# Signing the first sign matrix during attention, two chunks of the first sign layer ahead of the second, and no barrier between the stages

## What was changed

- GpSimd loads the first sign matrix in 16 pieces during the score part of attention; ScalarE signs each and stores the fp8 signs to HBM (`s1_h`).
- During the eight strips GpSimd loads the same matrix again, in its own orientation (`w1N`), 8 pieces, and VectorE adds up its absolute values, four reductions per strip.
- `stage_ffn` loads the finished signs (4 MB) after strip 6 and runs `layer1` of chunks 0 and 1 before `layer2` of chunk 0; there are two buffers of `h`. The second sign matrix is loaded, signed (in 32 pieces) and added up during those two.
- The barrier is gone; single waits stand in its place. SBUF and PSUM are laid out anew.

```diff
@@ stage_attn, GpSimd, per stored half of a score block
+                    for p in range(2):
+                        c = (n - 3 - 3 * p) // 6
+                        if n == 6 * c + 3 + 3 * p and 0 <= c < 8:
+                            if c >= 2:
+                                gpsimd.wait_ge(act_s, 2 * (c - 2) + p + 1)
+                            gpsimd.dma_start(out=w1s[c % 2][:, p * 2048:(p + 1) * 2048],
+                                             in_=d["d_w1T"][:, (2 * c + p) * 2048:(2 * c + p + 1) * 2048]).then_inc(ld_s[c % 2][p], 16)
...
+        def load_n(c):
+            if c:
+                gpsimd.wait_ge(dve_a, 4 * c)
+            gpsimd.dma_start(out=w1n[:], in_=d["d_w1N"][:, c * 4096:(c + 1) * 4096]).then_inc(ld_n, 16)
@@ stage_attn, ScalarE
+        def sign1(c, p):
+            scalar.wait_ge(ld_s[c % 2][p], 16 * (c // 2 + 1))
+            if c:
+                scalar.wait_ge(st_s[p], 16 * c)
+            scalar.activation(out=sg[:, p * 2048:(p + 1) * 2048], in_=w1s[c % 2][:, p * 2048:(p + 1) * 2048],
+                              func=AF.Sign, saturate=False).then_inc(act_s, 1)
+
+        def keep_s(c, p):
+            scalar.wait_ge(act_s, 2 * c + p + 1)
+            scalar.dma_start(out=s1_dram[c][:, p * 1024:(p + 1) * 1024], in_=sg.bitcast(BF16)[:, p * 1024:(p + 1) * 1024]).then_inc(st_s[p], 16)
@@ stage_attn, VectorE
+        def size1(c, jj):
+            vector.wait_ge(ld_n, 16 * (c + 1))
+            vector.tensor_reduce(out=a1[:, 4 * c + jj:4 * c + jj + 1], in_=w1n[:, jj * 1024:(jj + 1) * 1024], op=ALU.add,
+                                 axis=AX.X, apply_absolute_value=True).then_inc(dve_a, 1)
@@ stage_ffn, SyncE
+        sync.wait_ge(att["pe_c"], 4 * (NCH - 1))
+        for c in range(8):
+            sync.dma_start(out=sw1.bitcast(BF16)[:, c * 2048:(c + 1) * 2048], in_=s1_dram[c]).then_inc(ld_s1[c], 16)
@@ stage_ffn, GpSimd
-        for c in range(16):
+        gpsimd.wait_ge(att["pe_c"], NTT)
+        for c in range(8):
             if c >= 4:
-                gpsimd.wait_ge(act_s, c - 3)
...
+                gpsimd.wait_ge(act_s, 4 * (c - 3))
+                gpsimd.wait_ge(dve_2, c - 3)
+            gpsimd.dma_start(out=wst[:, (c % 4) * 4096:(c % 4 + 1) * 4096].rearrange("p (j n) -> p j n", j=4),
+                             in_=d["d_w2T"].rearrange("(j p) n -> p j n", p=128)[:, 4 * c:4 * c + 4, :]).then_inc(ld_w2[c], 16)
@@ stage_ffn, TensorE
+        layer1(0)
+        layer1(1)
+        tensor.wait_ge(ld_c, 32)
+        layer2(0)
+        layer2(1)
+        for q in range(2, NCH):
+            layer1(q)
+            layer2(q)
@@ stage_ffn, ScalarE
+        for r in range(2 * NTT):
+            gelu(r // NTT, r % NTT)
+            for j in range(NTT):
+                if r == 8 + 7 * j // 4:
+                    sign2(j)
@@ build
-        barrier(ctx)
```

More of the change, by code:

```diff
@@ L142, in __init__ @@
         self.t = {}
[L143 to L164, removed]
 def _sb(a, b):
@@ L276, in stage_attn @@
     gp_0, gp_band, gp_b, gp_z, gp_zp = sem("gp_0"), sem("gp_band"), sem("gp_b"), sem("gp_z"), sem("gp_zp")
+    ld_s = [[sem("ld_s%d%d" % (b, p)) for p in range(2)] for b in range(2)]
+    st_s = [sem("st_s%d" % p) for p in range(2)]
+    ld_n, act_s, dve_a, dve_a1 = sem("ld_n"), sem("act_s"), sem("dve_a"), sem("dve_a1")
     N_C = 3
@@ L284, in stage_attn, with e_half @@
     n_half = 2 * _sb(7, 7) + 2
+    def e_half(a, q, r):
+        return 2 * _sb(a, q) + r // 2
     def bands(a, b, r):
@@ L396, in pool_prog @@
                                      in_=est[:, (n % 4) * 1024:(n % 4 + 1) * 1024]).then_inc(st_e[n % 4], 16)
+                    for p in range(2):
[5 more added lines that the diff above has]
+                                             in_=d["d_w1T"][:, (2 * c + p) * 2048:(2 * c + p + 1) * 2048]).then_inc(ld_s[c % 2][p], 16)
+                    if q == NCH - 1 and a == 0 and h == 0:
+                        for p in range(2):
+                            gpsimd.wait_ge(st_s[p], 16 * 8)
                     if q == NCH - 1:
@@ L440, in pool_prog @@
             for _, kind, n in sorted(order):
-                if kind == 0:
+                if kind == 3:
+                    load_n(s)
+                elif kind == 0:
                     total(s + 1, n)
@@ L677, in act_prog @@
                         copy_tf(4 * q + n)
+                    if r % 2 == 1:
+                        at_half = e_half(a, q, r)
+                        for c in range(8):
+                            for p in range(2):
+                                if at_half == 6 * c + 12 + p:
+                                    keep_s(c, p)
+                            for p in range(2):
+                                if at_half == 6 * c + 11 + p:
+                                    sign1(c, p)
                     if q == NCH - 1:
@@ L877, in dve_prog @@
                 order.append((8 * (r + 1) + 0.5, 1, r))
+            for jj in range(4):
+                order.append((3 * jj + 13.0, 3, jj))
             for _, kind, n in sorted(order):
-                if kind == 1:
+                if kind == 3:
+                    size1(s, n)
+                elif kind == 1:
                     rows(4 * s + n)
@@ L886, in dve_prog @@
                 spread(s + 2)
+            if s == NCH - 1:
+                vector.wait_ge(dve_a, 4 * NCH)
+                vector.tensor_scalar(out=a1[:], in0=a1[:], scalar1=1.0 / D, scalar2=None, op0=ALU.mult).then_inc(dve_a1, 1)
             rows(4 * s + 3)
@@ L910, in place_fg @@
     at("sinu", NKT * 512, BF16, 120 * K)
[L911 to L914, removed]
+    at("xn", 2 * NKT * 512, BF16, 160 * K)
+    at("rr", 2 * NKT * 512, BF16, 0)
+    at("vv", NKT * 512, BF16, 16 * K)
+    at("sums", 2 * 1024, F32, 24 * K)
     at("xo", 4 * D, F32, 176 * K)
@@ L918, in place_fg @@
     at("dec", 2 * 512, BF16, 200 * K)
[L920 to L923, removed]
+    at("ang", 2048, F32, 32 * K)
+    at("turn", 2048, F32, 40 * K)
+    at("turni", 2048, I32, 48 * K)
+    at("iota", 512, F32, 56 * K)
     off = 205 * K + 256
@@ L956, in at @@
         return nc.alloc_sbuf_tensor_at("ff_" + name, [128, cols], dtype, offset=base + off)
[L959 to L963, removed]
+    hCs = [at("hC%d" % b, NTT * 512, BF16, 32 * b * K) for b in range(2)]
+    sw2 = at("sw2", NTT * 1024, F8, 64 * K)
+    wst = at("wst", 4 * 4096, BF16, 96 * K)
+    sw1 = at("sw1", NKT * T, F8, 128 * K)
+    xc = at("xc", 2 * NKT * 512, BF16, 160 * K)
     xo = at("xo", 4 * D, F32, 176 * K)
@@ L967, in stage_ffn, with hC @@
     xs = at("xs", 2 * D, BF16, 200 * K)
[L968 to L971, removed]
+    ones = at("ones", 128, F32, 204 * K)
+    b1 = at("b1", NTT, F32, 207 * K + 384)
+    ident = at("ident", 128, BF16, 207 * K + 512)
     st = at("st", 2 * 16, F32, 204 * K + 1024)
     epsc = at("epsc", 2, F32, 204 * K + 1152)
-    sum1 = at("sum1", 2 * 512, F32, 200 * K)
     sum2 = at("sum2", D, F32, 196 * K)
-    assert base + 205 * K + 192 <= nc.sbuf_usable_end - 32
+    assert base + 207 * K + 768 <= nc.sbuf_usable_end - 32
+    att = ctx.at
+    a1, at_st_o, at_dve_o = att["a1"], att["st_o"], att["dve_o"]
+    def hC(q):
+        return hCs[q == 1]
     def sem(name):
@@ L1018, in load_xn1 @@
                            in_=xn1_out[:, :, q * 512:(q + 1) * 512]).then_inc(fg_ldxn[q], 16)
-        load_xc(0)
         sync.dma_start(out=ident[:], in_=d["d_ident"]).then_inc(ld_c, 16)
         sync.dma_start(out=b1[:], in_=d["d_b1_col"]).then_inc(ld_c, 16)
-        load_xc(1)
+        sync.wait_ge(att["st_xT"], 16 * NCH)
+        sync.wait_ge(att["pe_t"], 2 * _n_turned(NCH))
+        load_xc(0)
+        for p in range(2):
+            sync.wait_ge(att["st_s"][p], 16 * 8)
+        sync.wait_ge(att["pe_c"], 4 * (NCH - 1))
+        for c in range(8):
+            sync.dma_start(out=sw1.bitcast(BF16)[:, c * 2048:(c + 1) * 2048], in_=s1_dram[c]).then_inc(ld_s1[c], 16)
+        sync.wait_ge(att["dve_a"], 4 * NCH)
+        sync.wait_ge(att["gp_z"], _n_plain(NCH))
         for i in range(4):
             load_x(i)
+        sync.wait_ge(att["gp_b"], NTT)
+        load_xc(1)
+        sync.wait_ge(pe_h, NTT)
+        load_xc(2)
+        sync.wait_ge(pe_h, 2 * NTT)
+        load_xc(3)
         for i in range(NTT + 1):
@@ L1041, in sync_prog @@
                     sync.dma_start(out=fg["need"][:], in_=d["d_need"]).then_inc(fg_const, 16)
-                    sync.wait_ge(act_s, 16)
+                if i == 8:
+                    sync.wait_ge(pe_o, 8)
                     sync.dma_start(out=iota[:], in_=d["d_iota512_row"][0:1, :].partition_broadcast(128)).then_inc(fg_iota, 16)
-                if i % 4 == 0 and 1 <= i // 4 < NCH - 1:
-                    sync.wait_ge(pe_h, NTT * (i // 4))
-                    load_xc(i // 4 + 1)
+                if i % 4 == 0 and 2 <= i // 4 < NCH - 2:
+                    sync.wait_ge(pe_h, NTT * (i // 4 + 1))
+                    load_xc(i // 4 + 2)
                 if i == 4 * (NCH - 1):
```

(111 more changed lines are left out.)

64 lines of the change are left out of this document (30 added, 34 removed).

## The computation

```python
x = x + _L0_attn_ref(xn, W, b) + _L0_ffn_ref(xn, w1, b1, w2, b2)   # xn: layernorm of x, 4096 x 1024 per core

def _binarize(w):
    alpha = mean(abs(w), axis=1, keepdims=True)
    return alpha * sign(w)

# _L0_ffn_ref; w1 is 4096 x 1024, w2 is 1024 x 4096
h   = gelu(xn @ _binarize(w1).T + b1)
out = h @ _binarize(w2).T + b2
```

## The kernel as it stood

| what | value |
|---|---|
| time, median of 3 | 2739.72 us (2736.5 to 2855.2) |
| time of the profiled execution | 2738.1 us |
| span of the profiled execution, slowest of 8 cores | 2736.6 us |
| spans of all cores | 2719.7 to 2736.6 us |
| TensorE, VectorE, ScalarE, GpSimd busy | 92%, 46%, 27%, 17% |
| HBM over the span | 215.00 MB read, 104.86 MB written |

### Profiler output for the unedited kernel

One profiled execution on the slowest core, in us unless ns is written; L12 is line 12 of the kernel. 1 busy time (PEld: TensorE's weight loads), 2 busy tenths in 40 slices (PEclk: granted clock), 3 DMA queues, 4 the chain that ended last, 5 costly groups with the idle time before them and its releaser, 6 DMA issues.

```text
span 2736.6 us, 33628 instructions; the slowest of 8 cores (2719.7 to 2736.6 us)
## 1 busy us (share of the span) xinstructions
PE 2526.2 (92%) x12400; PEld 1178.8 (43%) x12400; DVE 1247.9 (46%) x1390; ACT 742.3 (27%) x1053; POOL 477.0 (17%) x511
## 2 busy tenths in 40 slices
PE   6999987999998848299999999999998999999999
PEld 3554443554444323044444444444443444444444
DVE  5656644233434216932241203112059766766662
ACT  2443344323322106413332141231411211122111
POOL 1111111346677710000000000000002112211100
PEclk9999998999999979599999999999999999999999
DMA  7444345656655268440216112021370122011210
GB/s 187 164 168 154 131 155 173 215 181 213 214 189 180 82 152 127 68 108 10 93 26 128 47 47 93 28 66 47 70 172 9 70 77 78 24 62 70 77 62 31
DMA packets 137121, 290.59 MB, mean 106 GB/s; under 512 B 41088, under 2 KB 82432, under 8 KB 128768
## 3 DMA queue, kind: packets, MB, share of 16 engines
q1 hardware_dynamic: 92224, 185.14, 20.6%
q0 software_dynamic: 44736, 103.30, 14.8%
HBM read 215.00 MB, written 104.86 MB: 117 GB/s over the span
## 4 chain that ended last, share of the span: by engine, by line
PE 75%; DMA 7%; DVE 6%; POOL 4%; issue 4%; ACT 2%; DVEq 0%; POOLq 0%; ACTq 0%; SPq 0%
PE ff_ph L1119 16%; PE ff_po L1134 14%; PE at_fe L532 9%; PE fg_ps L1493 8%; PE at_fe L567 7%; DMA at_xr<-x 4%; PE fg_po L1531 4%; PE fg_pm L1531 4%; PE at_fe L518 4%; PE fg_ps L1469 3%; PE fg_pm L1538 2%; PE fg_po L1538 2%; DVE ff_a L1241 2%; POOL at_zp L370 1%; DMA ff_wst<-w1T 1%
## 5 line engine op out<-in xcount | busy, mean ns | idle before, releaser
L1134 PE MATMUL ff_po<-ff_sw,ff_hC 128*128 128x512 fp8e4 x2048 | 459.8, 386 | 51.0 <-ACT ff_sw L1203 51.0
L567 PE MATMUL at_fe<-at_fT,at_aT 128*128 128x512 bf16 x2048 | 460.8, 385 | 12.1 <-DVE at_xr L825 6.3
L1119 PE MATMUL ff_ph<-ff_xc,ff_sw 128*128 128x512 bf16 x2048 | 452.1, 382 | 20.2 <-ACT ff_hC L1165 17.0
L1134 PEld LDWEIGHTS ff_po<-ff_sw,ff_hC 128*128 128x128 bf16 x2048 | 201.2, 99 | 298.6 <-issue 69.3
L1119 PEld LDWEIGHTS ff_ph<-ff_xc,ff_sw 128*128 128x128 fp8e4 x2048 | 200.3, 99 | 265.7 <-issue 34.1
L567 PEld LDWEIGHTS at_fe<-at_fT,at_aT 128*128 128x128 bf16 x2048 | 201.0, 99 | 251.9 <-issue 28.3
L532 PE MATMUL at_fe<-at_fC 128*128 128x512 bf16 x1152 | 265.1, 387 | 2.0 <-ACT at_fC L668 1.0
L1165 ACT ACTIVATE ff_hC<-ff_ph,ff_b,ff_a 128x512 bf16<-128x512 f32 x256 | 197.3, 776 | 227.4 <-PE ff_ph L1119 227.3
L1493 PE MATMUL fg_ps<-fg_xn,fg_win 128*128 128x512 bf16 x1024 | 230.1, 379 | 0.1
L1565 ACT ACTIVATE fg_acts<-fg_ps,fg_binc 128x512 bf16<-128x512 f32 x128 | 87.0, 687 | 454.6 <-DVE fg_dec L1649 448.0
L1270 DVE RECIPROCAL ff_st<-ff_st 128x1 f32<-128x1 f32 x32 | 5.2, 164 | 392.1 <-ACT ff_st L1171 392.1
(11 more groups left out here) (148 smaller groups left out, 2525.3 us busy)
## 6 DMA issues: line engine op xcount, KB each, us to landing
at_ein<-e_h SPq DMA_DIRECT2D x64, 1024.0 KB, 6.8
e_h<-at_est POOLq DMA_DIRECT2D x72, 512.0 KB, 3.2
at_xt<-x SPq DMA_DIRECT2D x32, 512.0 KB, 6.5
at_xr<-x POOLq DMA_DIRECT2D x32, 512.0 KB, 6.9
x1p_h<-at_xr POOLq DMA_DIRECT2D x32, 512.0 KB, 3.1
ff_xo<-x1p_h SPq DMA_DIRECT2D x32, 512.0 KB, 4.7
x_h<-ff_xo SPq DMA_DIRECT2D x32, 512.0 KB, 2.8
fg_xo<-x_h SPq DMA_DIRECT2D x32, 512.0 KB, 6.0
```

What stands on the lines that cost most here:

```text
L567: ins = tensor.matmul(pfe[i % 2][:, n * 512:(n + 1) * 512], aT[s % 2][:, t * 2048 + b * 512 + r * 128:t * 2048 + b * 512 + (r + 1) * 128], ...
L1119: ins = tensor.matmul(ph[r % 2][:], sw1[:, k * T + j * 128:k * T + (j + 1) * 128], xc[:, (q % 2) * 4096 + k * 512:(q % 2) * 4096 + (k + 1) ...
L1134: ins = tensor.matmul(po[i % 2][:, n * 512:(n + 1) * 512], hC[:, j * 512 + s * 128:j * 512 + (s + 1) * 128], sw2[:, j * 1024 + n * 512:j * ...
```

## On the chip

New time over old: 0.9538, so faster.

The changed kernel took 2609.95, 2613.74 and 2613.9 us; the kernel before, on the same chip, 2736.5 and 2739.72 us. The ratio is 0.9538, with a 95% interval of 0.9522 to 0.9553. Times the 2738.1 us of the profiled execution before, that is 2611.6 us, some 126 us less.

What follows compares the result with a forecast made beforehand. The prediction took the kernel, where the change acts, to be bound by TensorE waiting for prepared sign weights. 2739.7 us less 124 lost, plus 5 for a stall and 10 for attention, gave 2631 us, range 2612 to 2662.

Steps and rivals of the forecast that it cites:

- The stretch behind attention: From attention's last product to the first row of layer 2: 194.3 us, of which 124 us were lost and would go.
- 70 us of undisturbed products: Between attention and the first row's end: 320 products of both sign layers at 0.22 us each.
- A stall of 5 us: TensorE behind attention: a gap of some 5 us when ScalarE meets the second matrix's first piece before it has landed.
- 10 us that it did not work out: In attention: 10 us added for the moved 16 signs on ScalarE, 32 reductions on VectorE and the loads.
- the loads of x that the row additions wait for: Attention's strips: row additions already wait for GpSimd (167.3 us), and it for loads of x (127.5 us); TensorE hardly feels it.
- the rest of the kernel: Behind the first row of layer 2: the forecast's sum has no term for it.
- The slower kernel: Moved loads, 16 MB, hold up score stores and loads of x, about 142 us felt in full: 2758 us; slower, chance 0.01.
- the rest of the lost time: Behind attention: what the 35.0 and 51.0 us leave of 124 us, put to Gelu waits, barrier and a 0.70 clock.

## Looking back

### Why the forecast was right in kind and too small

**The main cause of the 126 us** is that TensorE no longer waits for the preparation of the sign matrices. From attention's end to the end of the first row of layer 2 it waited 51.0 us for signs of the second matrix and 35.0 us for the first sum, and by these rows of the kernel before another 16.5 us (0.6 of it behind that row):
```profile
PE ff_ph L1119 <- ACT ff_hC L1165: 13.3, 8, 7.0
PE ff_ph L1119 <- ACT ff_sw L1155: 3.2, 1, 3.2
```
That is some 102 of 194.3 us; in the changed kernel 0.3 us of such waits are left. The other 92 us held work that took 69.5 us in the changed kernel; products between two waits ran at about half speed before:
```profile
1156.64 1.87 PE L1134 MATMUL ff_po<-ff_sw,ff_hC 128*128 128x512 fp8e4 x4 [6.67 <-ACT ff_sw L1203]
```
These took 0.47 us each, 512 products of layer 1 in the changed kernel 110.67 us, 0.22 each.

**How far the parts of the change go** is a budget: VectorE needs some 8.7 us for each piece (one reduction took 7.2 us), and what TensorE has to do before it needs the last sums is the cover. The table sets the time from attention's end to the end of VectorE's last sum against the work of TensorE up to the end of the first row of layer 2 (55.3 us for a chunk of layer 1, 14 for the row). Its rows are the changed kernel, and that kernel with layer 2 of chunk 0 put back before layer 1 of chunk 1, with the preparation of the first matrix put back behind attention, and with both:

| kernel | pieces behind attention | last sum after attention, us | cover, us | uncovered, us | less 12 us of attention | measured against the change |
|---|---|---|---|---|---|---|
| changed | 8 | 82.6 | 124.6 | none | | |
| old order | 8 | 83.4 | 69.3 | 14 | | +19 |
| first matrix back | 16 | 154.3 | 124.6 | 30 | 18 | +24 |
| both back | 16 | 156.7 | 69.3 | 87 | 75 | +78 |

Halving the pieces or doubling the cover each closes most of the gap, so the two parts of the change do for a good part the same thing: put back alone they cost 19 and 24 us, put back together 78. With the second chunk in advance, moving the first matrix through HBM is worth 24 us of the 126. The budget gives the size, and not always the place of the loss. With the first matrix put back TensorE did not wait for the last sum: it waited 20.9 us for the first piece and then followed VectorE's pace through chunk 0, and ended the row 38.0 us later than in the changed kernel (mean of the cores), where 30 were uncovered.

**These two parts are not the whole of it.** With both put back the kernel still took 49 us less than the kernel before. The place of the angle tables, below, is worth some 14 us of that. Two more differences were not tried by themselves. One is the missing barrier. The other is a wait that the diff drops: before, ScalarE signed a piece of the second matrix only when VectorE had added it up (`scalar.wait_ge(dve_2, c + 1)`). It waited seven times for that, 34.2 us in all, and TensorE's 51.0 us of waits for signs followed that pace, a piece every 8.5 us; with both parts put back and this wait gone, TensorE waited 25.9 us for signs and 10.7 for the last sum. How the remaining some 35 us divide stays open.

**The stretch behind attention was sized rightly.** The forecast put 124 us of lost time there; 121.8 us went on the mean of the cores, 124.8 us between the slowest ones. It had 70 us of undisturbed products in the stretch, and 69.5 us are left. The clock came with it: granted at 0.70 there before, 1.00 from 1000 to 1100 us after.

**A stall of 5 us did not come.** The forecast added it for ScalarE, which would want the first piece of the second matrix before it had landed. The piece had landed 12.1 us after its issue, at 1011.1 us, and ScalarE wanted it at 1012.65: a narrow miss.

**The price in attention was right in size, by a round guess.** For the signs, sums and loads that were moved into attention the forecast put 10 us that it did not work out; 12.1 were measured on the mean of the cores. With the first matrix back behind attention they are gone (attention ends at 975.8 us, 975.4 before). They show as longer waits of TensorE up to 980 us, 83.2 us against 72.2 on the mean of the cores: for ScalarE at the turned blocks (30.0 against 22.1) and for row additions (11.1 against 6.3). The forecast pointed to the loads of x that the row additions wait for; with most of the moved loads left out attention ended no earlier (989.1 us), and with nearly all the moved work of ScalarE and VectorE left out it ended at 986.6 (983.0 without the two cores that were granted a lower clock there). What makes the price stays open.

**The step that failed is the rest of the kernel, which the forecast put at nothing.** It ended its sum at the first row of layer 2 and took what follows as unchanged; that lost another 16.0 us. The diff also moves the computation of two angle tables on VectorE ahead of a normalization that waits for 32 Gelus (the part of the diff that is shown above leaves it out). TensorE had waited twice for that normalized row, 11.9 us in all, each time with slower products behind (15.22 us for the next 64 after the first, against 13.98); with only the tables put back the kernel took 2630.5 to 2636.6 us, 14 us more, and the two waits came back. So -124 + 5 + 10 should have read -122 + 0 + 12 - 16, which is -126, and the forecast of 2631 us was 19 us high, with a range whose lower end, 2612 us, lies just above the 2611.6 us of the ratio.

**The slower kernel did not come near.** The forecast's worst case had the moved loads felt in full, 142 us; all that was moved was felt with 12.

**The barrier counted for more than its meeting.** The forecast had put it down with the rest of the lost time. With a barrier put back into the changed kernel TensorE waited 40.4 us for the signs of the first matrix, and the kernel took 36 us more. That is not what the old barrier cost: it held no signs back, and TensorE's last product was followed by the first instruction of the stage, a load, after 5 us. It did hold back the first loads. With no barrier and the first matrix prepared behind attention TensorE waited 20.9 us for the first piece, where it had waited 35.0; how much of these 14 us is the barrier's no run shows, since the pieces are laid out differently too.

### What to carry to other kernels

When an engine prepares operands for another, write down how long the preparation runs and how much work of the waiting engine stands before its first use: less preparation and more cover are two ways to close one gap, and each is worth much less once the other stands (24 and 19 us here, where both together were worth 78). Read every hunk of a diff for what it does to the order on an engine; a computation moved to where its engine waits anyway was worth as much here as the price of all that was moved. In the changed kernel what a barrier would cost is the loads that it keeps from starting early, and not the meeting itself.

### What the runs showed of the hardware

VectorE's sum of absolute values over 1024 contiguous bf16 values took 1.21 us (1.18 ns each); over 4096 values read with a step of 512 or 1024 it took 7.2 us (1.76 ns each). So adding up the first matrix in its own orientation took 38.6 us of VectorE in place of 57.2, apart from its second trip over HBM. The Trainium skill, Advanced Engine Details and Errata, SBUF Cachelines, says that accesses that each touch another line of 16 bytes pay a penalty; the rows agree in direction, with a factor of 1.5. They do not single the step out: the contiguous form writes one sum, the others 512 and 1024 sums (7.2 us for either number).

With a barrier put back, eight loads from SyncE's queue and four from GpSimd's, issued within some 25 us (with the first loads of a chunk and of x beside them), landed after 37.9 and 37.2 us at the median. In the changed kernel, where the signs had been loaded before, the same four of GpSimd landed after 20.1 us, and the signs themselves after 11.8. The Trainium skill, DMA: Bandwidth & Descriptors, Issuing engines are not separate DMA queues, says that transfers started by different engines run on the same 16 DMA engines and interleave; the slower landing agrees with this.

Signs interleaved with Gelus cost ScalarE no table load in the timeline after the change, from 996 to 1108 us: a sign over 1024 columns took 1.04 us between Gelus of 0.78 us.
